# A fused attention, expert, state-space and FP4 block on eight cores: scatters paced anew, set 1's maxima ahead of the sorted rows, activation tables loaded by hand

## What was changed

It does five things. GpSimd's scatters are held to other tiles, at a rate of one for 1.6 tiles from the third scatter on, and the last three wait for exponentials of set 0, with the band cuts of the tiles passed done between them. SyncE sends the maxima of set 1 before it waits for the scatters and reads the sorted rows. TensorE turns the last groups of sorted rows one tile earlier (two groups behind tile 5, none behind tile 7), and reads the first two expert numbers at tile 4 of set 1 instead of tile 7. The transposes of the first half of the second layernorm stand ahead of the last part of the output projection. ScalarE's tables are loaded by explicit instructions, which drops the automatic loads; exponential and logarithm are taken from one set.

```diff
@@ SyncE, attention(pair)
                 for s in (pair, pair + 1):
-                    if s == 1:
-                        sorted_rows()
                     sp.wait_ge(S["nmT_r"], s + 1)
                     for h in range(HPS):
                         sp.dma_start(qs[s % 2][R_MAX:R_MAX + 3, h, :], nmT[3 * h:3 * h + 3, :]).then_inc(S["mp_in"], 16)
+                    if s == 1:
+                        sorted_rows()
                     if pair == 0:
                         expert_weights(s)
@@ GpSimd
+            def keep_band(w):
+                pool.wait_ge(S["p_r"], w + 1)
+                v = pt[w % 3][:, :, 0, :]
+                pool.affine_select(out=v, in_=v, compare_op=ALU.is_ge, fill=0.0, base=0,
+                                   pattern=[[0, HPS], [-1, P]], channel_multiplier=1).then_inc(S["kept_p"], 1)
+
             pool.wait_ge(S["xs_zero"], 16)
             pool.wait_ge(S["xn0_r"], 2)
+            w = 0
             for k in range(TOPK):
                 pool.wait_ge(S["slot_r"], k + 1)
                 for i in range(TILES):
                     tiles = SCATTER_EVERY[0] * (k * TILES + i - SCATTER_FIRST) // SCATTER_EVERY[1]
                     if tiles > 2 * TILES:
-                        pool.wait_ge(S["p_r"], tiles - 2 * TILES)
+                        while w < tiles - 2 * TILES:
+                            keep_band(w)
+                            w += 1
                     elif tiles > 0:
                         pool.wait_ge(S["max_r"], tiles)
                     pool.indirect_dma_start(out=xs_d, out_offset=bass.IndirectOffsetOnAxis(slot[:, k, i:i + 1], 0),
                                             in_=xn0[:, i, :], in_offset=None).then_inc(S["sorted"], 16)
-            def keep_band(w):
...
-            for w in range(2 * TILES):
+            for w in range(w, 2 * TILES):
                 keep_band(w)
@@ ScalarE
+            def tables(name):
+                act.preload_act_table_set(name)
+
             act.wait_ge(S["cst"], 3)
-            act.activation(root_s[:, :], eps_s[:, :], ACT.Sqrt)
+            tables("sqrt_and_others")
             deviations(0, 0)
...
-            act.activation(root_s[:, :], eps_s[:, :], ACT.Exp)
+            tables("natural_log_exp_and_others")
...
             def attention(pair):
                 if pair:
+                    tables("natural_log_exp_and_others")
                     minus_max(pair)
...
                         if (s, i) == (1, TILES - 1):
-                            act.activation(root_s[:, :], one_s[:, :], ACT.Silu)
+                            tables("silu_and_others")
...
-            act.activation(root_s[:, :], one_s[:, :], ACT.Sqrt)
+            tables("sqrt_and_others")
...
-            act.activation(root_s[:, :], one_s[:, :], ACT.Silu)
+            tables("silu_and_others")
             for g in range(2):
                 conv_out(g, 0)
             normalised(1)
             act.wait_ge(S["xnT1_c"], 2)
             act.sem_inc(S["xnT1_r"], 1)
+            tables("natural_log_exp_and_others")
             softplus(0)
...
                 if k == SILU_AT:
+                    tables("silu_and_others")
                     for i in range(2):
                         hidden_gate(i)
                     for g in range(2):
                         conv_out(g, 1)
                     for i in range(2, OWN):
                         hidden_gate(i)
+                    tables("natural_log_exp_and_others")
...
+            tables("silu_and_others")
             for g in range(2):
                 act.wait_ge(S["gate_p"], g + 1)
@@ TensorE, attention(pair)
-                    if (s, i) == (1, TILES - 1):
+                    if (s, i) == (1, 4):
                         pe.wait_ge(S["expert_r"], 1)
                         for t in range(2):
                             expert[t] = pe.value_load(tile_expert[0:1, t:t + 1], min_val=0, max_val=EXPERTS - 1)
                     values(s, i)
                     if s == 1 and i in FFN_WEIGHTS_AT:
                         ffn_weights(FFN_WEIGHTS_AT.index(i))
-                    if s == 1 and i in TURN_AT:
-                        turn_rows(TURN_AT.index(i))
+                    for k in range(N_TURN if s == 1 else 0):
+                        if TURN_AT[k] == i:
+                            turn_rows(k)
@@ TensorE, behind the second pair
+            turn(1, 0)
             pe.wait_ge(S["att_r"], 2 * SETS)
             out_part(SETS - 1, 4, TILES)
-            turn(1, 0)
@@ constants
-TURN_AT = (2, 3, 4, 5, 6, 7)
-SCATTER_FIRST, SCATTER_EVERY = 4, (3, 2)
+TURN_AT = (2, 3, 4, 5, 5, 6)
+SCATTER_FIRST, SCATTER_EVERY = 2, (8, 5)
```

More of the change, by code:

```diff
@@ L532, in _ @@
                                             in_=xn0[:, i, :], in_offset=None).then_inc(S["sorted"], 16)
-            def keep_band(w):
-                pool.wait_ge(S["p_r"], w + 1)
-                v = pt[w % 3][:, :, 0, :]
-                pool.affine_select(out=v, in_=v, compare_op=ALU.is_ge, fill=0.0, base=0,
-                                   pattern=[[0, HPS], [-1, P]], channel_multiplier=1).then_inc(S["kept_p"], 1)
-            for w in range(2 * TILES):
+            for w in range(w, 2 * TILES):
                 keep_band(w)
```

## What the kernel has to compute

```python
def reference(x, ...):
    xn = _layernorm(x)
    x = x + _L0_attn_ref(xn, Wqkv, bqkv, Wout, bout) + _L0_ffn_ref(xn, wqkv, w1, w2)
    xn = _layernorm(x)
    return x + _L1_attn_ref(xn, ...) + _L1_ffn_ref(xn, w_gate, w_up, w_down)

def _L0_attn_ref(x, Wqkv, bqkv, Wout, bout):      # x is (4, 1024, 128), 16 heads of 8
    ...
    scores = jnp.where(abs(i - j) <= 64, q @ k.T * 8 ** -0.5, finfo.min)
    return softmax(scores) @ v @ Wout + bout

def _L0_ffn_ref(x, wqkv, w1, w2):                 # 8 experts, the 2 best for every token
    ...
    top_logits, idx = jax.lax.top_k(logits, 2)
    scores = softmax(top_logits)
    out = sum over the two experts e of scores_e * ((silu(a) * g) @ w2[e].T)   with a, g = split(x @ w1[e].T)

def _L1_attn_ref(x, ...):                         # state space: 256 channels, 16 states
    xs, res = split(x @ W_in)
    u = silu(conv(xs) + conv_b)
    delta = clip(softplus(dt_raw @ W_dt + b_dt), 0.001, 0.1)
    h_t = exp(delta_t * A) * h_(t-1) + delta_t * u_t * B_t
    y_t = sum_n(h_t * C_t) + u_t * D
    return y * silu(res) @ W_out

def _L1_ffn_ref(x, w_gate, w_up, w_down):         # all operands rounded to blockwise FP4
    return fp4_linear(silu(fp4_linear(x, w_gate)) * fp4_linear(x, w_up), w_down)
```

## Where the time went without the edit

| | before |
|---|---|
| median of 3 executions | 346.82 us (345.01 to 347.26) |
| profiled execution | 342.73 us, slowest core's span 341.0 us, other cores from 329.7 |
| PE busy | 258.0 us (76%) |
| DVE busy | 228.3 us (67%) |
| ACT busy | 161.4 us (47%) |
| POOL busy | 158.5 us (46%) |
| mean granted clock of TensorE, by core | 0.868 to 0.885 of full speed |

### Its profile

How to read it: one execution, slowest core, us unless ns; L and a number is a source line. 1 busy time by engine, 2 the same in 40 slices (tenths; PEclk the granted TensorE clock), 3 DMA queues, 4 the chain that set the end, 5 groups by cost and what they waited for, 6 DMA issues and landing times. The chain is left out here.

```text
span 341.0 us, 5702 instructions; the slowest of 8 cores (329.7 to 341.0 us)
## 1 busy us (share of the span) xinstructions
PE 258.0 (76%) x2006; PEld 162.1 (48%) x2006; DVE 228.3 (67%) x464; ACT 161.4 (47%) x248; POOL 158.5 (46%) x178
## 2 busy tenths in 40 slices
PE   0787575969979999998989987986730337787665
PEld 0445243847746777776667774342410102442213
DVE  3477287994255333337866957347798789889993
ACT  2262156463744344420257633346796774444450
POOL 7300745451300000004455400008999999898990
PEclk9997555595999999999999996998695577999999
DMA  7767852875635111111110000038621457120001
GB/s 175 205 228 134 183 143 67 324 190 190 98 81 92 34 31 33 31 56 33 34 34 22 18 2 0 0 81 173 145 66 38 133 194 192 70 62 0 1 0 31
DMA packets 23555, 30.88 MB, mean 91 GB/s; under 512 B 4736, under 2 KB 15680, under 8 KB 22696
## 3 DMA queue, kind: packets, MB, share of 16 engines
q1 hardware_dynamic: 22088, 28.23, 32.6%
q0 software_dynamic: 1024, 2.10, 2.0%
q10 hardware_dynamic: 416, 0.20, 0.4%
HBM read 24.32 MB, written 6.09 MB: 89 GB/s over the span
## 5 line engine op out<-in xcount | busy, mean ns | idle before, releaser
L664 ACT ACTIVATE pt<-ps 128x1024 f32<-128x1024 f32 x32 | 32.1, 1024 | 22.4 <-PE ps L929 22.2
L574 POOL TENSOR_TENSOR ks<-du,qs 128x512 f32<-128x512 f32 x32 | 39.7, 1278 | 0.0
L1335 DVE TENSOR_REDUCE negmax<-ps 128x4 f32<-128x768 f32 x32 | 29.8, 954 | 13.7 <-issue 5.4
L560 POOL DMA_INDIRECT x_in<-sorted_y_d,slot x8 | 8.0, 1003 | 63.5 <-DMA sorted_y_d<-sres 58.9
L929 PE MATMUL ps<-qs,ks 76*128 76x128 bf16 x256 | 31.2, 239 | 6.7 <-DMA qs<-nmT 3.2
L539 POOL TENSOR_SCALAR_AFFINE_SELECT pt<-pt 128x512 f32<-128x512 f32 x26 | 20.1, 774 | 32.6 <-ACT pt L664 32.5
L1152 PE MATMUL ps<-w1T,ident 128*128 128x512 f32 x44 | 23.0, 649 | 13.5 <-DVE w1T L1508 13.3
L753 ACT ACTIVATE ps<-delta,A_s 128x512 f32<-128x512 f32 x32 | 21.8, 691 | 21.7 <-DVE w1T L1502 21.3
L531 POOL DMA_INDIRECT sorted_x_d<-xn,slot x16 | 15.7, 980 | 32.3 <-DVE slot L1300 22.1
L905 PE MATMUL ps<-ks,qs 73*64 73x192 bf16 x256 | 21.5, 309 | 11.0 <-issue 7.0
L929 PEld LDWEIGHTS ps<-qs,ks 76*128 76x128 bf16 x256 | 23.1, 108 | 12.8 <-issue 3.7
(11 more groups left out here) (278 smaller groups left out, 601.5 us busy)
## 6 DMA issues: line engine op xcount, KB each, us to landing
qs<-b_d SPq DMA_DIRECT2D x32, 256.0 KB, 6.1
w1T<-in_w1T SPq DMA_DIRECT2D x2, 1408.0 KB, 10.3
ks<-k_parts_d SPq DMA_DIRECT2D x36, 72.0 KB
qs<-q_parts_d SPq DMA_DIRECT2D x12, 192.0 KB
sorted_x_d<-zeros SPq DMA_DIRECT2D x1, 1472.0 KB, 9.1
cs<-c_d SPq DMA_DIRECT2D x5, 256.0 KB, 10.4
w2T<-in_w2T SPq DMA_DIRECT2D x2, 512.0 KB, 5.2
sorted_y_d<-u SPq DMA_DIRECT2D x4, 256.0 KB, 2.3
```

Source lines behind the costliest of these rows:

```text
L574: pool.tensor_tensor(dBu[g][k % RING], du[:, g, h * HALF:(h + 1) * HALF], bs[k % B_RING], ALU.mult).then_inc(S[("dBu0_r", "dBu1_r")[g]], 1)
L664: act.activation(pt[w % 3][:, :, :, :], bank(2 * (i % 2), 2), ACT.Exp, scale=float(DH) ** -0.5).then_inc(S["p_r"], 1)
L1335: dve.tensor_reduce(negmax[:, i, :].rearrange("p (b h) -> p b h", b=2), score_rows(s, i), AX.X, ALU.max, negate=True).then_inc(S["max_r"], 1)
```

## Timing with the edit

The kernel now needs 4.5% less time.

The changed kernel takes 329.23 us (median of 4 executions, 328.02 to 331.61) against 346.45 us before: ratio 0.9546, 95% interval 0.9487 to 0.9605 (the two medians alone give 0.950). Timed a second time, beside the kernel before on another occasion, it took 330.41 us against 345.28, ratio 0.9602 (0.9522 to 0.9682). The profiled execution took 331.61 us, with a slowest span of 329.9 us. In some executions of most kernels here, the one before included, a pair of cores or a whole die took longer than the others, often at a lower granted clock; the ratios leave them out, and where too few others remain for a kernel, its stages are read instead of its time.

A forecast was written before the change was run, and what follows sets the result against it. It took TensorE in the first two attention sets to be held by two things in turn; 3.2 + 2 + 2 - 1 - 1 + 2 + 1.3 = 8.5 us off 346.8 gave 338.3, forecast as 338.5 us, range 334.5 to 344.5.

The forecast's parts named there:

- The spread scatters: GpSimd, first attention sets: three scatters between band cuts cost 1 us, sorted rows read about 6 us later another 1 us.
- the join: After the second pair of sets: transposes fill TensorE's 2.02 us wait for attention, so the convolution starts 2 us earlier.
- the maxima of set 1 sent ahead of the sorted rows: First two attention sets: TensorE's 3.2 us wait goes, and the slow-clock stretch behind it gets some 2 us shorter.
- The earlier turns of the sorted rows: Before the expert loop: the last turn comes one tile earlier, removing a 0.96 us wait, copy and turn: about 2 us.
- The tables: Between TensorE's result and the step sizes GpSimd waits for: the logarithm's separate 1.28 us load goes, 1.3 us gained.
- The other dropped loads: In the scan, and a hand load before set 2: hidden behind GpSimd, VectorE or TensorE, so worth nothing.
- The way to slower: Sorted rows need up to 21 us, turns begin at 98, ten late, end near 351 us; chance of slower 0.06.

## Review

### Why the prediction was wrong

The forecast was 338.5 us, 8 us off, with a range from 334.5 us; the kernel measured 329.2 us, 17 us off, and 15 us in a second comparison. The direction and the main part were right. Two steps failed. The spread scatters were booked as 2 us of cost and nothing else; they cost about 0.7 us and shorten the stage ahead of the exponentials, by 0.9 us in the mean core and more on the slowest. And the join behind the second pair of sets was sized at 2 us and gave 3.7 us.

**The main cause: the maxima of set 1 sent ahead of the sorted rows. Right.** They were given 5.2 us: 3.2 us of TensorE's wait and 2 us from the slow clock behind it. With this order alone in the kernel before, the stretch from the first exponential to the first expert activation fell from 38.7 to 32.8 us in the median core, so 5.9 us of the gain are this step's. The wait was 1.8 to 3.7 us on the eight cores and is gone; the granted clock behind it was 0.56 to 0.78 and is 1.00 on all eight.

**The earlier turns of the sorted rows. Right.** They were given 2 us; putting them back, with the old pacing in both kernels, cost 1.9 us (1.6 ahead of the expert loop and 0.4 in it; two profiles of one kernel differ by 0.45 us there).

**The spread scatters. Wrong, and the largest miss.** The prediction charged 1 us for band cuts that wait behind scatters on GpSimd and 1 us for sorted rows that arrive late, and saw nothing else. The first is about 0.7 us: with the new pacing TensorE waits 0.6 to 0.8 us for a band cut on 30 of 32 cores. The second did not come: the last scatter was issued at 68.5 us, the rows were read from 70.9 us, at most 2.4 us later, where the prediction had them about 6 us later than before; they were 4 us later, and their first use had no wait. What it left out is that scatters in flight stretch the score stage, from the first score matmul to the last row maximum of the first pair, ahead of the exponentials. That stage takes 18.1 to 19.0 us on all cores when no scatter falls into it, and 32 to 35 us on four cores when all 16 are issued at once. With the old pacing 11 to 15 of the 16 were issued in it, with the new one 10 to 12. Over four profiles each, the longest score stage of a profile was 25.5 us in the mean with the old pacing and 21.6 us with the new one, and the mean of all cores 21.1 and 19.8 us. The metric is the slowest core, so up to 3.9 us can count, but the core with the longest score stage is not always the slowest. The trace of the kernel before had the sign: the score stage took 21.3 to 23.6 us on the four cores of die 0 and 19.0 to 19.1 us on die 1, and only one core's waits were read.

**The join. Right in kind, too small.** The join is the stretch from the last exponential of the second pair to the first convolution activation. The prediction counted the order of transposes and output projection alone, 2 us. It is 1.55 us: with the transposes put back behind the output projection, the join took 15.0 us instead of 13.5 us on six of eight cores. On the other two it took 17.8 us, since the granted clock fell after 1.9 us of idle time and the convolution took up to 9.49 instead of 7.11 us; with more idle matmuls in place of that wait, the clock fell on no core. In the kernel before, this row of TensorE's timeline shows the same loss:

```profile
208.66 9.48 PE L1064 MATMUL ps<-by_turns,wc_s 128*128 128x512 f32 x16 [1.09 <-ACT by_turns L732]
```

Its median join was 17.2 us; with the transposes ahead it is 13.5 us on all 48 cores of six profiles. The term is 3.7 us: 1.6 us of order and 2.1 us of clock. The clock's part is in part luck of the profiles: seven of eight cores lost it in the kernel before, but only three of eight with the maxima sent first and nothing else, where the median join was 15.1 us. For the slow stretch behind the wait for the maxima the prediction had priced the clock, for this one it had not.

**The tables. Right.** One load between exponential and logarithm was given 1.3 us; the stage from the step sizes' first result to their first product went from 5.66 to 4.24 us on all cores, 1.42 us, and the scan's first step came 1.4 us earlier. The prediction let GpSimd wait for the step sizes; on four cores GpSimd's first product came no earlier (6.5 to 6.7 us behind the first result, 6.5 to 6.6 before), as it then waited for a DMA, and the scan's start went by VectorE. The other dropped loads, in the scan, showed next to nothing: from its first step to the end 107.6 us before and 107.3 us in the second profile of the changed kernel. The Trainium skill's page "ScalarE: Activation LUTs", section "Table sets: the hidden batching unit", says that one set holds both functions, and the trace agrees: the logarithm starts at 212.58 us, with no load behind the exponential of 212.04. The same page of the Trainium skill, section "What ACT_TABLE_LOAD costs", puts a switch at about 2.66 us, of which 1.28 us are the load. Here the load is 1.28 us and the whole switch cost 1.42 us, and the measurement decides.

**The sum.** In the median core: 5.9 (maxima) + 1.9 (turns) - 0.6 (band cuts) + 0.6 (the expert loop, 50.55 to 50.00 us with the maxima first) = 7.8 us up to the end of the loop, where the stages from the first exponential on measured 7.7 us (89.3 to 81.6); then 3.7 us at the join and 1.4 us at the step sizes: 12.9 us. The score stage adds 0.9 to 1.3 us in the mean core. In the second comparison the median core gained 12.9 us, and the slowest core came closer to it, 2.6 us behind it instead of 4.7: 15.0 of the 15.3 us. How much of these 2.1 us is the score stage and how much the clock at the join is not shown. The two profiled executions differ by 11.1 us only (342.73 to 331.61): the one before was faster than the four that were timed, and in the changed one six cores had a granted clock of 0.81 in the last 60 us, 2.1 us longer. So the gain is 14 to 17 us by the ratios and medians, and the runs don't tell how much of the first comparison's 17 us is chance of the executions.

**The way to slower** was sorted rows that come 10 us late. It did not come: the first group of rows was turned at 81.3 us, 7 us earlier than before, right behind the values of its tile.

**Left open.** Why scatters delay the score stage is not settled. On a stalled core VectorE's maxima start 0.02 us after TensorE's semaphore, which rises up to 15 us after the matmuls' recorded ends; so either TensorE or its signal is late. It is not a conflict of VectorE with GpSimd within a core: the cores of the other die issued the same 16 scatters beside the same maxima and lost nothing. The Trainium skill's page "SBUF — State Buffer", section "Who interferes with whom", fits that: a VectorE instruction with at most one input in SBUF, outside the modes with two ports, doesn't contend with GpSimd, and these maxima read only PSUM. That the stall is seen on one die at a time points to something that its cores share; which, was not tried.

### What to carry to other kernels

Read the starts of a stage on all cores, not on the slowest alone: where cores that do the same work take 19.1 and 23.6 us for it, an unpriced wait hides there, and with the slowest core as the metric it can count in full. Space indirect DMAs out of a stage that bounds the kernel, even if they stand on an idle engine and their data is wanted only later; but not ahead of work that the next stage waits for, as holding all 16 back cost 19 us at the first band cut. And whenever a wait of TensorE is removed, price the matmuls behind it at the full clock as well: at the maxima that brought about as much as the wait itself (5.9 us in all, the wait 3.0 us in the median core), and at the join 2.4 us on a core whose clock fell.

### What the runs showed of the hardware

- With 16 scatters issued by GpSimd without a pause, TensorE's signal to VectorE came up to 15 us after the recorded end of its matmuls, and VectorE's row maxima stood idle for up to 10.75 us at a time (core 3). The four cores of that die took 32.1 to 35.2 us for a stage that the other die's cores ran in 19.0 to 19.2 us. In each of the eight other profiles that had scatters in this stage, all cores over 20.5 us in it lay on one die.
- The same idle time of TensorE, 1.93 us, was followed by a granted clock of 0.73 (mean, with 0.5 in it) on one core and of 1.00 on another.
- Beside 0.5 (1.2 GHz) and 1.00 (2.4 GHz), stretches with a granted clock of 0.81 appear. In the first profile of the changed kernel six cores had it in the last 60 us: the scan's second half took 54.1 us and the end behind it 6.56 us there, against 53.0 and 5.57 us on the two others. The Trainium skill's page "TensorE: Matmul & The Clock Gate", section "Seeing it yourself", names this level, 13/16, and puts it on a whole die; here cores 0 and 1 kept 1.00 while cores 2 and 3 of the same die had 0.81.
